# Two chained attention layers with two expert layers on 8 cores: the first router's logits of batches 1 to 3 by heads out of the attention units

## The chip, the cores and the metric

One Trainium2 chip, all 8 cores. Each core computes 256 of the 2048 rows of the output and nothing is exchanged between cores. The metric is the device time of the slowest core in microseconds (us), the median of several runs.

## The reference, cut to what matters

`x` is (4, 512, 128), the context (4, 154, 96). Four layers follow each other, each added to `x`:

1. cross attention over the context, 16 heads of 8 (softmax, then `Wo`);
2. a mixture of 8 experts: each token goes to the one expert with the largest logit, and an expert takes at most 256 tokens in the order of the tokens;
3. cross attention with 8 heads of 64;
4. a mixture of 16 experts of which 4 are taken, with a shared expert.

```python
logits = xt @ wg                        # wg: 128 x 8, xt: layer norm of x after layer 1
idx = argmax(softmax(logits))
mask = one_hot(idx, 8)
locations = cumsum(mask, axis=0) - mask # over all 2048 tokens
mask = mask * (locations < 256)
```

Because of the running count, a core must know the choice of every token ahead of its own. So every core computes the first attention for all four batches, though it keeps the result of its 256 rows alone; of the other tokens only the choice of an expert is wanted, the place of the largest of 8 logits.

## The kernel before, in words

A core orders the batches so that its own comes first (batch 0) and its own 256 rows are the first two tiles of 128 of it. The first attention runs in 8 jobs: job k is batch k // 2 and half k % 2 of the heads, 8 heads each. The order of the work is written by hand as a table of beats. TensorE (PE), VectorE (DVE) and ScalarE (ACT) each loop over `for beat in range(FIRST_BEAT, LAST_BEAT + 1)` and do at each beat what the tables at lines 69 to 93 put there. Job k begins at beat 10 k; each of its 10 beats has one tile of scores (`score`, L777, bank 4 or 5) and one exponential (`exp`, L520). Beats below 0 prepare: rows are normalised and transposed, queries, keys and values computed. Between beats the engines meet through semaphores; each engine takes its instructions in order.

For every job PE further computes, two jobs ahead, the largest score of each query and head (`maximum`, 8 times two products, L763, banks 2, 3 and 6, 7, reduced by DVE at L1209), turns these maxima (`maxima_turn`, L811, bank 0, called MISC); ACT negates them into `negm` (L549) and SP sends them by DMA (L351) into the stacked queries `asked`, from which the scores of the job read them. After the exponentials come three units (`unit`, L790, four products each) that multiply the weights by the values `v` and collect 8 heads times 9 columns (8 values and a sum) in bank 1. ACT copies that out (`oT`, L555), PE turns it back (`values_turn`, L818), and DVE divides by the sums (`normalise`, L1220 and L1224) into `ao0`, a half per job.

After each odd job a batch is complete, and the choice is made for it: PE turns `ao0` (`attended_turn`, L828), ACT copies it to `aoT0` (L560), PE multiplies `xr` (the batch's rows, transposed) by `wgc` (the centred router weights, L837) and `aoT0` by `wogc` (which is `Wo` times `wgc`, L840) in one sum, ACT copies the logits to `lgs` (L565), PE turns them (L931), and DVE finds the largest and marks it in `mkr` (`first_choice`, L1236 to L1241). These steps stand at beats 15 to 20 of the odd jobs (`ATT_TURN` to `ROUTE`). For batch 0 `aoT0` also gives the output of the core's own rows (`OWN_OUT`).

The values of a batch come from `values_in` on PE (L695, in two halves of 4 products with a window of the context each) and `values_in` on ACT (L492): for batches 0, 1 and 2 ahead of beat 0 (`VALUES_AT`, banks 5, 4, 5), for batch 3 at beats 57 and 58 (bank 0).

The core's own rows go through their own layer norm and router at beats 63 to 71 (`OWN_TURN` L864, `OWN_LOGIT` L944, the choice on DVE at L1288 to L1305, `OWN_HOT` L950), and then the experts: the mask is spread over partitions (`spread`, L847), DVE multiplies (`mxr`, L1309), PE multiplies by the experts' weights (L966, `EXPERT_MM`). `places` (L854) counts the tokens of the other batches from `mkr`; it needs every choice, that of batch 3 last (`LAST_PLACES`, beat 91). Then follow the keys of the second attention (`keys1` L725, `fold1` L738), the second attention (L1001 to L1047) and the second expert layer (to L1429).

## Time and profile before

| | |
|---|---|
| median of 3 runs | 156.26 us (155.2 to 156.64) |
| the profiled execution | 156.15 us |
| span of its cores, first to last instruction | 150.7 to 153.2 us |
| PE busy | 139.6 us, 91% of the span |
| DVE, ACT, POOL busy | 103.4, 86.3, 34.4 us |

The span runs from the first to the last instruction of a core; the time of the execution is 2.95 us longer than the span of its slowest core. A line number such as L777 is the line of the kernel before that issued an instruction. A product of four-byte numbers stands in the trace as two instructions, a transpose as one.

### The profile page before, as it was taken

The page shows a single profiled execution, that of the slowest core. Times are in us where ns is not written, and L with a number is a line of the kernel's source. Part 1 is how long each engine was busy: PE and PEld are TensorE (multiplying, and loading weights), DVE is VectorE, ACT ScalarE, POOL GpSimd, SP SyncE. Part 2 cuts the span into 40 slices and gives each one's busy share as a digit, 9 for nine tenths or more (in the row PEclk, how much of TensorE's full clock was granted, in tenths as well). Part 3 has the DMA queues.
Part 4 walks back from the last instruction along what each step waited for, and adds up shares of the span by engine and source line. Part 5 has one row for each costly group of instructions (what it writes and reads, how often), then busy time and mean ns, then how long its engine had stood idle before and what let it go on. Part 6 is the DMA issues. An engine that isn't in the chain of part 4 may idle for free.

```text
span 152.9 us, 2725 instructions; the slowest of 8 cores (150.7 to 153.2 us)
## 1 busy us (share of the span) xinstructions
PE 139.6 (91%) x943; PEld 79.3 (52%) x943; DVE 103.4 (68%) x300; ACT 86.3 (56%) x189; POOL 34.4 (22%) x42
## 2 busy tenths in 40 slices
PE   6899998779898989999799998999999999999892
PEld 1643857233442443444244635233497689977791
DVE  4698779867866866969769742436465586364892
ACT  3359434566666756846567557787130588326920
POOL 5639983973002920001000000000000300001000
PEclk9999999999999999999999999999999999999999
DMA  4861215321394582050220260000000000000001
GB/s 89 185 219 36 69 30 130 84 69 34 81 266 157 151 216 110 0 166 0 62 104 0 51 239 4 4 0 0 0 0 4 0 0 0 4 0 0 2 0 34
DMA packets 7552, 9.95 MB, mean 65 GB/s; under 512 B 2060, under 2 KB 6148, under 8 KB 7412
## 3 DMA queue, kind: packets, MB, share of 16 engines
q1 hardware_dynamic: 6980, 9.33, 21.7%
q10 hardware_dynamic: 560, 0.46, 1.2%
q8 instruction: 7, 0.11, 0.3%
q14 instruction: 5, 0.04, 0.1%
HBM read 8.06 MB, written 1.67 MB: 64 GB/s over the span
## 4 chain that ended last, share of the span: by engine, by line
PE 62%; DMA 14%; DVE 10%; SPq 5%; ACT 3%; issue 3%; POOL 1%; DVEq 0%; ACTq 0%
PE banks L790 13%; PE banks L777 9%; PE banks L763 6%; DMA k_parts<-kp 4%; DMA asked<-negm 4%; DVE mx L1209 3%; PE banks L1092 3%; PE banks L1027 3%; PE banks L1001 3%; PE banks L1121 2%; PE banks L966 2%; SPq L355 2%; DMA wkv<-w_kv 2%; DMA asked<-q_parts 2%; PE banks L828 2%
## 5 line engine op out<-in xcount | busy, mean ns | idle before, releaser
L1209 DVE TENSOR_REDUCE mx<-banks 128x4 f32<-128x616 f32 x64 | 48.7, 795 | 16.9 <-PE banks L763 16.8
L520 ACT ACTIVATE pt<-banks 128x512 f32<-128x512 f32 x80 | 45.2, 593 | 20.1 <-PE banks L777 19.9
L777 PE MATMUL banks<-asked,keys 128*128 128x512 f16 x80 | 29.9, 383 | 1.8 <-DMA asked<-negm 1.1
L763 PE MATMUL banks<-keys,asked 128*128 128x308 f16 x128 | 27.1, 296 | 2.3 <-DVE mx L1209 1.3
L790 PE MATMUL banks<-pt,v 128*32 128x512 f32 x192 | 25.6, 605 | 0.0
L777 PEld LDWEIGHTS banks<-asked,keys 128*128 128x128 f16 x80 | 8.0, 102 | 22.1 <-ACT pt L520 14.9
L434 POOL TENSOR_TENSOR rstd<-ve,consts_f 128x2 f32<-128x2 f32 x3 | 2.2, 720 | 74.1 <-DVE ve L1157 57.9
L763 PEld LDWEIGHTS banks<-keys,asked 128*128 128x128 f16 x128 | 11.6, 100 | 13.0 <-DVE mx L1209 4.0
L403 POOL TENSOR_SCALAR xn<-xs,mv,rstd 128x128 f32<-128x128 f32 x12 | 9.4, 797 | 0.3
L555 ACT ACTIVATE oT<-banks 128x512 f32<-128x512 f32 x8 | 4.8, 597 | 8.1 <-PE banks L790 8.1
L651 PE MATMUL banks<-zeros 128*128 128x512 bf16 x24 | 8.1, 481 | 1.2 <-DVE zeros L1172 1.2
L431 POOL TENSOR_SCALAR xr<-xr,w_first_s 128x2048 f32<-128x2048 f32 x1 | 5.4, 5448 | 13.1 <-DMA xr<-xT 13.1
L695 PEld LDWEIGHTS banks<-wkv,ctx_wide 112*128 112x128 f32 x64 | 7.8, 192 | 0.3
L695 PE MATMUL banks<-wkv,ctx_wide 112*128 112x36 f32 x64 | 7.8, 270 | 0.0
L790 PEld LDWEIGHTS banks<-pt,v 128*32 128x32 f32 x192 | 3.8, 108 | 6.2 <-issue 3.8
L1309 DVE TENSOR_TENSOR mxr<-banks,lnT 128x256 f32<-128x256 f32 x8 | 3.3, 421 | 5.5 <-PE banks L847 5.3
L818 PE MATMUL banks<-consts_f,oT 128*128 128x128 f32 x32 | 4.9, 276 | 0.3 <-ACT oT L555 0.2
L395 POOL TENSOR_TENSOR rstd<-ve,consts_f 128x4 f32<-128x4 f32 x4 | 4.1, 1022 | 4.4 <-DVE ve L1157 4.3
L651 PEld LDWEIGHTS banks<-zeros 128*128 128x128 bf16 x24 | 2.8, 118 | 4.4 <-issue 2.2
L1152 DVE BATCH_NORM_STATS2 st<-xs 128x6 f32<-128x128 f32 x20 | 4.4, 279 | 0.8 <-DMA xs<-x 0.8
L966 PE MATMUL banks<-w_late_s,mxr 128*128 128x128 f32 x32 | 4.9, 288 | 0.0
L1027 PE MATMUL banks<-v,pt 128*128 128x130 f32 (+1 forms) x40 | 4.8, 270 | 0.0
(211 smaller groups left out, 217.9 us busy)
## 6 DMA issues: line engine op xcount, KB each, us to landing
w_late_s<-w_late SPq DMA_DIRECT2D x4, 596.0 KB, 4.6
q_parts<-qp SPq DMA_DIRECT2D x9, 128.0 KB, 2.3
asked<-q_parts SPq DMA_DIRECT2D x6, 192.0 KB, 3.0
xs<-x SPq DMA_DIRECT2D x4, 256.0 KB, 7.9
xr<-xT SPq DMA_DIRECT2D x1, 1024.0 KB, 7.2
consts_b<-const_b SPq DMA_DIRECT2D x1, 608.0 KB
wkv<-w_kv SPq DMA_DIRECT2D x1, 451.5 KB
k_parts<-kp SPq DMA_DIRECT2D x3, 115.5 KB
```

The costliest lines, as they stand in the source:

```text
L403: g.tensor_scalar(xn[:, b, i, :], xs[:, t, :], mv[:, t, 0:1], rstd[:, t:t + 1], ALU.subtract, ALU.mult).then_inc(s["ln_xnp"], 1)
L431: g.tensor_scalar(xr[:], xr[:], bo0c, None, ALU.add).then_inc(s["xr_bias"], 1)
L520: a.activation(pt0[:, t % PT, :], ps[SCORES[t % 2]], ACT.Exp, scale=SCALE0).then_inc(s["a_exp"], 1)
L651: mm(ps[bank], zeros[:, 0:P], zeros[:], start=True, stop=True)
L695: last = mm(ps[VALUES_BANK[b]][:, w * n:(w + 1) * n], ctx_wide[:, b, WINDOW_AT[w]:WINDOW_AT[w] + P], wv0[:, WINDOWS[w][1]], start=True, st ...
L763: last = mm(ps[MAXIMA[t % 2] + r][:, 0:2 * NK], qst[:, b, g, i * P:(i + 1) * P], kst[:, key_at(b, g), r * 2 * NK:(r + 1) * 2 * NK], start= ...
L777: mm(ps[SCORES[t % 2]], kst[:, key_at(b, g), j * P:(j + 1) * P], qst[:, b, g, :], start=True, stop=True).then_inc(s["a_s"], 1)
L790: last = mm(ps[VALUES][c:c + VW, :], v0[:, k // 2, 2 * (k % 2) + g, 2 * ENTRY[j, z]:2 * ENTRY[j, z] + 2] .rearrange("p a w -> p (a w)"), p ...
L818: last = transpose(ps[VALUES][:, q * P:(q + 1) * P], oT[:, k % 2, q * P:(q + 1) * P], ident)
L966: last = mm(ps[6 + q][:, 0:D], mxr[:, e, q * P:(q + 1) * P], weT[:, e, :], start=False, stop=(e == E0 - 1))
L1027: last = mm(ps[g][:, f * (HD1 + 1):(f + w) * (HD1 + 1)].rearrange("p (w d) -> p w d", w=w), pt1[:, i, c * P:(c + 1) * P], v1[:, WINDOW[j]: ...
L1209: v.reduce_max(mx[:, k % 2, :, m % 2, m // 2].rearrange("p (r a) -> p r a", r=2), banks[:, at:at + 2, 0:2 * NK].rearrange("p r (a k) -> p ...
```

## The change

For batches 1 to 3 the values are replaced. Where a head had its 8 values `Wv`, it now has the 8 numbers `Wv` times that head's rows of `Wo wgc`: its share in the 8 logits. The attention units then give, per head, 8 shares of the logits in the place of 8 values, and the sum over the 16 heads is the attention's part of the logits, already with the tokens on the partitions. So `attended_turn`, the copy to `aoT0`, the product with `wogc`, the copy to `lgs` and the turn back go for these three batches; batch 0, whose attended values are wanted, keeps them.

- `FOLD_HEADS` (beat 0, DVE) copies the value weights to `wvr` and lays `wogc` out by heads in `blk`; `FOLD_VALUES` (beat 2, PE) multiplies `wvT` by `blk` in bank 1; `FOLD_IN` (beat 3, DVE) copies the result over the values in `wvr`.
- The values of batches 1 and 2 therefore can't be computed ahead of beat 0: they move to beats 10, 11 and 20, 21, those of batch 3 from 57, 58 to 39, 40, all in bank 0.
- The rows' part of the logits of all three batches is computed at once: 12 products at beat 45 (`ROWS_LOGITS`), a copy on ACT (46), three turns (47), a copy to `rows_lg` (48).
- DVE sums the heads of each job from job 2 on (`heads_sum`, into `part` or `sums`, right behind `normalise`), adds `rows_lg` to the first half (`rows_base`) and that to the second half (`chosen`), and makes the choice from `chosen` in place of the bank. The choices stand at beats 30, 50, 68 and 85 (before: 30, 50, 70 and 90).
- The own rows' layer norm, logits and choice move up (turn at 51, logits at 56, choice on DVE at 64, `OWN_HOT` at 67), through bank 0; the spreads begin at 69, the products of the experts at 78, `keys1` at 77 with banks 2 and 3 in place of 4 and 5; `PLACES` is at 84, `LAST_PLACES` at 86 (before: 91).
- The constants in `consts_b` are loaded one job earlier; `w_first` grows by 112 columns (`wvT`), the late constants by 16 (`heads`). Some semaphores are merged. `aoT1` shares its memory with `xn`.

```diff
-VALUES_AT = {(0, 0): -17, (0, 1): -16, (1, 0): -12, (1, 1): -11, (2, 0): -6, (2, 1): -4, (3, 0): 57, (3, 1): 58}
-VALUES_IN = {0: -15, 1: -10, 2: -3, 3: 60}
+VALUES_AT = {(0, 0): -17, (0, 1): -16, (1, 0): 10, (1, 1): 11, (2, 0): 20, (2, 1): 21, (3, 0): 39, (3, 1): 40}
+VALUES_IN = {0: -15, 1: 12, 2: 22, 3: 41}
+FOLD_HEADS, FOLD_VALUES, FOLD_IN = 0, 2, 3
+ROWS_LOGITS, ROWS_OUT, ROWS_TURN, ROWS_IN = 45, 46, 47, 48
+BASE_AT, ROUTE_AT = {49: 1, 55: 2, 75: 3}, {30: 0, 50: 1, 68: 2, 85: 3}
...
@@ PE @@
                     if b == 1:
-                        pe.wait_ge(s["qd_low2"], 1)
+                        pe.wait_ge(s["v_rows"], 1)
+                        pe.wait_ge(s["q0_lo"], 2)
                     if b == 2:
-                        pe.wait_ge(s["v0_in"], 2)
+                        pe.wait_ge(s["q0_lo"], 3)
                     if b == 3:
-                        pe.wait_ge(s["a_neg"], 7)
+                        pe.wait_ge(s["r0"], 1)
...
+                if beat == ROWS_LOGITS:
+                    pe.wait_ge(s["a_neg"], 6)
+                    for b in range(1, B):
+                        last = logits_x(b, (b - 1) * P)
+                    last.then_inc(s["a_lg"], 1)
+                if beat == ROWS_TURN:
+                    pe.wait_ge(s["a_lgs"], 2)
+                    for b in range(B - 1):
+                        last = transpose(ps[MISC][:, b * P:(b + 1) * P], lgs[:, b * P:(b + 1) * P], ident)
+                    last.then_inc(s["a_lgT"], 1)
+                if beat == FOLD_VALUES:
+                    pe.wait_ge(s["v_blk"], 2)
+                    mm(ps[VALUES][0:CR, 0:H0 * E0], wvT, blk[:].rearrange("p h e -> p (h e)"), start=True, stop=True)\
+                        .then_inc(s["wogc_ps"], 1)
...
                 if beat == OWN_HOT:
-                    pe.wait_ge(s["ld_tail"], 48)
+                    pe.wait_ge(s["a_mx"], MG * JOBS)
+                    pe.wait_ge(s["ld_cb"], 16)
                     pe.wait_ge(s["b_mk"], 1)
...
@@ DVE @@
+            def heads_sum(k):
+
+                dve.wait_ge(s["a_nrm"], k + 1)
+                half = ao0[:, :, D // 2 * (k % 2):D // 2 * (k % 2 + 1)].rearrange("p q (a e) -> p q e a", e=E0)
+                v.tensor_reduce((sums if k % 2 else part)[:], half, AX, ALU.add).then_inc(s["a_sum"], 1)
+
+            def rows_base(b):
+                dve.wait_ge(s["a_sum"], 2 * b - 1)
+                dve.wait_ge(s["x_in"], 1)
+                c(tt(base[:], part[:], rows_lg[:, QT * (b - 1):QT * b, :], ALU.add))
...
-                dve.wait_ge(s["a_lgT"], b + 1)
-                lg = ps[MISC][:, 0:P].rearrange("p (t e) -> p t e", t=QT)[:, :, 0:E0]
+                if b == 0:
+                    dve.wait_ge(s["a_lgT"], 1)
+                    lg = ps[MISC][:, 0:P].rearrange("p (t e) -> p t e", t=QT)[:, :, 0:E0]
+                else:
+                    dve.wait_ge(s["a_sum"], 2 * b)
+                    c(tt(chosen[:], sums[:], base[:], ALU.add))
+                    lg = chosen[:]
```

On PE, job 1's beats 10 to 12, where the values of batch 1 come in (`banks<-wvr,ctx_wide`; scores are `banks<-asked,keys`, maxima `banks<-keys,asked`, units `banks<-pt,v`). Before:

```order
L777 MATMUL banks<-asked,keys 128x512
L763 MATMUL banks<-keys,asked 128x308 x2
L777 MATMUL banks<-asked,keys 128x512
L763 MATMUL banks<-keys,asked 128x308 x2
L790 MATMUL banks<-pt,v 32x512 x4
L777 MATMUL banks<-asked,keys 128x512
L763 MATMUL banks<-keys,asked 128x308 x4
```

Now:

```order
L796 MATMUL banks<-asked,keys 128x512
L782 MATMUL banks<-keys,asked 128x308 x2
L714 MATMUL banks<-wvr,ctx_wide 128x36 x4
L796 MATMUL banks<-asked,keys 128x512
L782 MATMUL banks<-keys,asked 128x308 x2
L714 MATMUL banks<-wvr,ctx_wide 128x36 x4
L811 MATMUL banks<-pt,v 32x512 x4
```

Two halves of four products stand in the two beats ahead of job 0's last unit; the same two rows come in again one job later, for batch 2.

On PE, the end of job 7, from the turn of its values (`banks<-consts_f,oT`) on: the products of the experts (`banks<-w_late_s,mxr`), the places (`banks<-mko,consts_b` and `banks<-mkr,consts_b`) and, before, the logits of batch 3 (`banks<-consts_f,ao` to `banks<-consts_f,lgs`) and the keys of the second attention (`banks<-ctx_wide,wkv`). Before:

```order
L818 MATMUL banks<-consts_f,oT 128x128 x4
L725 MATMUL banks<-ctx_wide,wkv 128x154 x4
L828 MATMUL banks<-consts_f,ao 128x128 x4
L966 MATMUL banks<-w_late_s,mxr 128x128 x2
L973 MATMUL banks<-mko,consts_b 128x16
L974 MATMUL banks<-mko,consts_b 128x8
L854 MATMUL banks<-mkr,consts_b 128x16 x12
L837 MATMUL banks<-xr,wgc 32x128 x4
L840 MATMUL banks<-aoT,wogc 32x128 x4
L966 MATMUL banks<-w_late_s,mxr 128x128 x2
L931 MATMUL banks<-consts_f,lgs 128x128
L966 MATMUL banks<-w_late_s,mxr 128x128 x4
```

Now:

```order
L841 MATMUL banks<-consts_f,oT 128x128 x4
L1005 MATMUL banks<-w_late_s,mxr 128x128 x4
L1012 MATMUL banks<-mko,consts_b 128x16
L1013 MATMUL banks<-mko,consts_b 128x8
L878 MATMUL banks<-mkr,consts_b 128x16 x12
L1005 MATMUL banks<-w_late_s,mxr 128x128 x6
L878 MATMUL banks<-mkr,consts_b 128x16 x4
```

The turn of `ao`, the two products of the logits and the turn of `lgs` are gone from between the products of the experts; `keys1` (L725) has moved ahead of the last units.

On DVE, job 5's end, from the division (`ao<-banks,rec`) on. Before:

```order
L1224 TENSOR_TENSOR ao<-banks,rec 128x4x64
L1288 TENSOR_REDUCE col<-banks 128x2
L1289 TENSOR_TENSOR lsh<-banks,col 128x2x8
L1293 TENSOR_REDUCE col<-lex 128x2
L1294 RECIPROCAL col<-col 128x2
L1295 TENSOR_TENSOR own_pin<-lex,col 128x2x8
```

Now:

```order
L1265 TENSOR_TENSOR ao<-banks,rec 128x4x64
L1272 TENSOR_REDUCE sums<-ao 128x32
L1366 TENSOR_REDUCE col<-lex 128x2
L1367 RECIPROCAL col<-col 128x2
L1368 TENSOR_TENSOR own_pin<-lex,col 128x2x8
```

The sum of the heads stands behind the division; the own logits' two steps (L1288, L1289) were taken some beats earlier, so the own choice starts right behind it.

## Rows read from the trace of the kernel before

**Rows 1.** Spans of three cores and their mean granted clock:

```profile
core 0: 153.2 us, clock 0.989
core 1: 150.7 us, clock 1.000
core 2: 152.7 us, clock 1.000
```

**Rows 2.** The page's busy time, share of the span, instructions:

```profile
PE 139.6 (91%) x943; PEld 79.3 (52%) x943; DVE 103.4 (68%) x300; ACT 86.3 (56%) x189; POOL 34.4 (22%) x42
```

**Rows 3.** Timeline, PE of core 2: start, duration, instructions [idle before, releaser]:

```profile
28.00 0.39 PE L777 MATMUL banks<-asked,keys 128*128 128x512 f16 x1 [0.24 <-DMA asked<-negm]
...
31.81 0.44 PE L763 MATMUL banks<-keys,asked 128*128 128x308 f16 x2 [0.78 <-DMA asked<-q_parts]
```

**Rows 4.** Core 0's windows: stretch, length, five engines' busy time, PE clock, DMA:

```profile
28.00:29.00 1.00, 0.48 (x2) 0.21 (x3) 0.74 (x2) 0.00 (x0) 1.00 (x2) 0.50 0.48 128
...
31.00:32.00 1.00, 0.84 (x4) 0.19 (x2) 1.00 (x5) 0.95 (x2) 0.36 (x6) 0.96 0.91 310
```

**Rows 5.** Timeline, PE of core 0, batch 3's values in jobs 5 and 6:

```profile
86.31 0.98 PE L695 MATMUL banks<-wkv,ctx_wide 112*128 112x36 f32 x8
87.12 0.39 PE L777 MATMUL banks<-asked,keys 128*128 128x512 f16 x1
```

**Rows 6.** Timeline, PE of core 0, batch 1's logits:

```profile
74.31 0.66 PE L828 MATMUL banks<-consts_f,ao 128*128 128x128 f32 x4 [0.96 <-DVE ao L1224]
74.81 0.38 PE L777 MATMUL banks<-asked,keys 128*128 128x512 f16 x1
...
76.96 0.42 PE L837 MATMUL banks<-xr,wgc 128*32 128x128 f32 x8
77.20 0.40 PE L840 MATMUL banks<-aoT,wogc 128*32 128x128 f32 x8
77.54 0.39 PE L777 MATMUL banks<-asked,keys 128*128 128x512 f16 x1
...
79.33 0.33 PE L931 MATMUL banks<-consts_f,lgs 128*128 128x128 f32 x1
79.50 0.38 PE L777 MATMUL banks<-asked,keys 128*128 128x512 f16 x1
```

**Rows 7.** Timeline, PE of core 0, two later waits of the choices:

```profile
94.55 0.63 PE L828 MATMUL banks<-consts_f,ao 128*128 128x128 f32 x4 [0.60 <-DVE ao L1224]
...
117.80 0.26 PE L854 MATMUL banks<-mkr,consts_b 128*128 128x16 bf16 x4 [0.38 <-DVE mkr L1241]
```

**Rows 8.** Timeline, DVE of core 0, the last batch's division and choice:

```profile
113.28 0.42 DVE L1224 TENSOR_TENSOR ao<-banks,rec 128x256 f32<-128x256 f32 x1
...
116.63 0.19 DVE L1236 TENSOR_REDUCE top<-banks 128x4 f32<-128x32 f32 x1 [1.02 <-PE banks L931]
...
117.55 0.19 DVE L1241 SCALAR_TENSOR_TENSOR mkr<-pout,consts_f 128x32 bf16<-128x32 f32 x1
```

**Rows 9.** Timeline, core 0, around beat 10: PE, then DVE:

```profile
38.63 0.43 PE L763 MATMUL banks<-keys,asked 128*128 128x308 f16 x2
38.90 0.38 PE L777 MATMUL banks<-asked,keys 128*128 128x512 f16 x1
...
38.45 0.74 DVE L1169 SCALAR_TENSOR_TENSOR qp<-banks,w_first_s,qp 128x512 f16<-128x512 f32 x1
```

**Rows 10.** Timeline, ACT of core 0: job 5's maxima negated, the own rows copied:

```profile
73.40 0.25 ACT L549 ACTIVATE negm<-banks 32x128 f16<-32x128 f32 x1
...
94.36 0.36 ACT L568 ACTIVATE lnT<-banks 128x256 f32<-128x256 f32 x1
```

**Rows 11.** Timeline, DVE of core 0, the choice of the own rows:

```profile
97.84 0.17 DVE L1293 TENSOR_REDUCE col<-lex 128x2 f32<-128x16 f32 x1 [1.90 <-ACT lex L571]
...
99.48 0.17 DVE L1304 TENSOR_SCALAR mko<-own_pout 128x16 bf16<-128x16 f32 x1
```

**Rows 12.** The page's group of DVE's maxima: busy, mean ns, idle before, releaser:

```profile
L1209 DVE TENSOR_REDUCE mx<-banks 128x4 f32<-128x616 f32 x64 | 48.7, 795 | 16.9 <-PE banks L763 16.8
```

More of the change, by code:

```diff
@@ L82 @@
 KEYS_BANK = 7
-VALUES_BANK = (5, 4, 5, 0)
+VALUES_BANK = (5, 0, 0, 0)
 ROUTER_IN, ROUTER_FOLD = -5, -3
@@ L236, in build @@
         wgc, wogc = sb("wgc", [P, 32]), sb("wogc", [P, 32])
-        lgs = sb("lgs", [P, P])
+        lgs = sb("lgs", [P, (B - 1) * P])
+        blk, wvr = sb("blk", [P, H0, E0]), sb("wvr", [CR, H0 * VS])
+        part, sums = sb("part", [P, QT, E0]), sb("sums", [P, QT, E0])
+        base, chosen = sb("base", [P, QT, E0]), sb("chosen", [P, QT, E0])
+        rows_lg = sb("rows_lg", [P, (B - 1) * QT, E0])
         pout = sb("pout", [P, QT, E0])
@@ L449, in _ @@
             act.dma_start(wf[:, wf_first:], w_first[:, wf_first:]).then_inc(s["ld_wf"], 16)
-            act.wait_ge(s["zeros"], 1)
-            a.activation(lgs[:], zeros[:, 0:P], ACT.Exp)
+            act.wait_ge(s["cleared"], 1)
+            a.activation(lgs[:, 0:P], zeros[:, 0:P], ACT.Exp)
             act.wait_ge(s["ld_cf0"], 16)
@@ L829, in attended_turn, with logits_x, logits @@
                 last.then_inc(s["a_at"], 1)
-            def logits(b):
-                pe.wait_ge(s["a_ate"], b + 1)
-                if b == 0:
-                    pe.wait_ge(s["xr_bias"], 1)
+            def logits_x(b, first):
                 for q in range(QT):
-                    mm(ps[MISC][32 * q:32 * q + 32, 0:P], wgc[:], xr[:, (QT * b + q) * P:(QT * b + q + 1) * P],
-                       start=True, stop=False)
+                    last = mm(ps[MISC][32 * q:32 * q + 32, first:first + P], wgc[:],
+                              xr[:, (QT * b + q) * P:(QT * b + q + 1) * P], start=True, stop=(b > 0))
+                return last
+            def logits():
+                pe.wait_ge(s["a_ate"], 1)
+                pe.wait_ge(s["xr_bias"], 1)
+                logits_x(0, 0)
                 for q in range(QT):
@@ L1257, in _ @@
                     normalise(k)
-                if (k := job_at(beat, ROUTE)) is not None and k % 2:
-                    first_choice(k // 2)
+                    if k > 1:
+                        heads_sum(k)
+                if beat in BASE_AT:
+                    rows_base(BASE_AT[beat])
+                if beat in ROUTE_AT:
+                    first_choice(ROUTE_AT[beat])
+                if beat == FOLD_HEADS:
+                    dve.wait_ge(s["ld_cf"], 16)
+                    dve.wait_ge(s["wgc_in"], 2)
+                    v.tensor_copy(wvr[:], wkv[:, D:]).then_inc(s["v_blk"], 1)
+                    tt(blk[:], wogc[:, 0:E0].unsqueeze(1).broadcast_to([P, H0, E0]),
+                       heads.unsqueeze(2).broadcast_to([P, H0, E0]), ALU.mult).then_inc(s["v_blk"], 1)
+                if beat == FOLD_IN:
+                    dve.wait_ge(s["v_blk"], 1)
+                    dve.wait_ge(s["wogc_ps"], 2)
+                    v.tensor_copy(wvr[:].rearrange("c (a g w) -> c a g w", a=GH, w=VS)[:, :, :, 0:E0],
+                                  ps[VALUES][0:CR, 0:H0 * E0].rearrange("c (g a e) -> c a g e", g=NG0, e=E0))\
+                        .then_inc(s["v_rows"], 1)
                 for k, m in maxima_at(beat):
@@ L1447, in _constants @@
     order = _token_tiles(core)
+    for h in range(H0):
+        cf[HD0 * h:HD0 * (h + 1), at["heads"].start + h] = 1
     cf[:, at["prior"]] = [t < min(order[:OT]) for t in order]
```

152 lines of the change are left out of this document (84 added, 68 removed).

## The prediction

> **What bounds the kernel now.** I read the list of cores first, then the page's busy times, then the timelines of PE, DVE and ACT side by side. Six cores have spans of 152.3 to 153.2 us, two of 150.7 and 150.9; three of the eight are shown [rows 1]. PE is busy for 91% of the span and no other engine for more than 68% [rows 2]. The timeline shows why that share is to be believed here: from job 0's middle to the last of the places nearly every PE instruction starts when the one ahead has issued, and PE's own idle time is a handful of waits of 0.2 to 1 us. In the first beats it is different. A core that sets the time waits there for two DMAs: the negated maxima at beat 0, 0.24 us, and the stacked queries at beat 5, 0.78 us [rows 3]. These hang on SP's chain of DMAs, not on PE. So PE work taken out ahead of beat 5 is worth nothing on such a core, and PE work put in behind it costs its full price, unless it falls into one of the waits.
>
> **The change part by part.** I price by start to start on core 0.
>
> *Values moved into the loop.* A half of a batch's values holds PE from 86.31 to 87.12, 0.81 us [rows 5]. Batches 1 and 2 come from ahead of beat 0, where PE waits anyway, into beats 10, 11, 20 and 21: 4 x 0.81 = +3.2 us. Batch 3 only moves inside the loop: 0.
>
> *Logits taken out.* Per batch the turn of `ao` takes 74.31 to 74.81, the two products 76.96 to 77.54, the turn of `lgs` 79.33 to 79.50: 0.50 + 0.58 + 0.17 = 1.25 us [rows 6]. Three batches: -3.75 us. The third lies behind the loop, but PE is full there too.
>
> *Logits put in.* The rows' part takes 0.24 a batch (76.96 to 77.20), so 0.72 at beat 45, and 0.1 for the change of tile that the second product showed (0.34 against 0.24). The three turns cost at most three times the single one, 0.51, at least three quarters of the four in the turn of `ao`, 0.37 [rows 6]; I take 0.4, since they follow each other as those four do. Together +1.2 us. `FOLD_VALUES` is one product of 128 columns; four such need 0.24 to 0.34 here [rows 6], so it is at most 0.3, and it stands at beat 2, under the wait of 0.78 [rows 3]: 0, and +0.3 where that cover is gone.
>
> *Waits taken out.* PE waits for `ao` 0.96 and 0.60 us ahead of the turns of batches 1 and 2, and 0.38 for the last choice [rows 6, 7]: -1.9 us. The long chain of the last batch, from the end of `ao` at 113.70 to `top` at 116.63 [rows 8], looks like 2.9 us to gain. It isn't: PE fills it with products of the experts and stands idle for 0.38 only. What replaces it on DVE (a sum of heads, `chosen`, then the 1.1 us from `top` to `mkr`) is some 1.8 us, and PE has the five remaining expert products and the places to do meanwhile, so PE stays late and not DVE.
>
> *Waits put in.* Behind each waiting instruction stand PE's scores, hence ACT's exponentials and everything else.
> (a) Beat 10: the values of batch 1 use bank 0, which the low half of the queries must have left. PE arrives at 38.90; DVE has finished that half at 38.45 + 0.74 = 39.19 [rows 9]: +0.3.
> (b) Beat 45: the rows' logits wait for the maxima of job 5 to be negated. PE was there at 74.31 - 0.96 = 73.35 [rows 6]; ACT ends at 73.40 + 0.25 = 73.65 [rows 10]: 0.3, and something for the step from engine to engine, so 0.3 to 0.5; I take +0.4. Part of the 0.96 comes back so.
> (c) Beat 53: the turn of the maxima waits for ACT's copy of the own rows, which ACT has in the middle of its exponentials. Between 0 and the copy's own 0.36 [rows 10]; I take +0.25, nearer to the row.
> (d) Beat 67: `OWN_HOT` waits for the own choice, 97.84 to 99.65, so 1.8 us [rows 11], and this now starts behind `ao` and the new sum. How much of it PE can fill with scores and a unit no row of before shows: between 0 and 0.96, PE's longest wait for DVE in rows 6; I take +0.3, since PE waited for this choice before the change too.
> (e) Beats 73 to 76: the spreads wait for `mxr` on DVE, and now a sum of heads (0.42, below) and `base` (0.19) come in between: 0 to 0.6; I take +0.4.
> Sum: 0.3 + 0.4 + 0.25 + 0.3 + 0.4 = +1.65; with each at its bound 0 and +2.6.
>
> *DVE.* Six sums of heads over 256 numbers: between 0.42, what the division over 256 takes [rows 8], and 0.80, a maximum over 616 [rows 12]; I take 0.42. With three `base` and three `chosen` of 0.19 (`top` and `mkr` have that size [rows 8]) DVE gets 3.7 us more. Ahead of its 64 maxima it waits for PE by 16.8 us in all, 2.1 a job [rows 12], so I count 0 on the path beyond (d) and (e). The Trainium skill ("VectorE: DVE Perf Modes", Rules for kernel authors) speaks against such a sum: a reduce runs at one element a cycle whatever its type and is the op to keep off a hot path. By the page's 0.96 GHz its 256 elements would be an estimated 0.27 us and a fixed part, which is not above what I take. The rule would make the sum another one only if DVE were the path, by the price in rival 3.
>
> *Sum.* +3.2 + 1.2 - 3.75 - 1.9 + 1.65 = +0.4 us, with cancelling terms of 3 us each. The profiled execution took 156.15 us, 0.11 less than the median of the runs shown; I keep what lies around the span as it is. 156.15 + 0.4 = 156.5 us.
>
> **The rivals.** About 1%, 1.6 us, is what a measurement of this kernel can tell from no change.
>
> 1. *The new waits don't arise.* The values now stand between two maxima, so DVE, which trails PE there, catches up (at beat 40 its layer norm of the own rows would run under 0.8 us of values), and `ao`, the choice and `mxr` come earlier against PE. For it: DVE waits for PE ahead of many maxima. Against: the chains of (b) and (d) begin on PE itself. Without the 1.65 us, and with half of that 0.8 gained: 156.5 - 2.05 = 154.4 us.
> 2. *The clock.* Core 0 ran at a granted clock of 0.50 from 28 us on (1.2 GHz), after a stretch in which PE had been waiting, and was back at 0.96 of full speed by 31 to 32 us [rows 4]; core 2, at 1.000 over the run, did not fall [rows 1]. The change takes 3.2 us of PE work out of just that stretch, so it may fall on all cores and earlier. The fold at half speed no longer fits under the wait at beat 5, and each us of half clock behind that wait costs 0.5 us of lost work. If it lasts for 3 us behind it, +1.5 and 0.3 for the fold: 158.3 us. Against: core 0's low stretch ended about where its wait for the DMAs did, and its span is only 0.5 us above core 2's, which began waiting too and kept its clock. The Trainium skill has the rule behind this ("TensorE: Matmul & The Clock Gate", What's actually happening): half speed is the default and only activity lifts it. By that rule a quieter start makes this rival likelier; core 0's rows agree with it.
> 3. *DVE becomes the bound.* In jobs 2 to 5 DVE's chain of maxima, division and sum paces PE, since a maximum's bank is wanted again two maxima later. At half of the added 3.7 us on the path: +1.85, 158.3 us; all of it 160.2. For it: two of PE's three removed waits were for DVE [rows 6, 7]. Against: its 68% [rows 2].
> 4. *The start gets shorter after all,* so that the change takes work from the path where it seems to take it from a wait. Core 1's span is 2.0 to 2.5 us shorter than the other two [rows 1]; if the slow cores made up half of 2.0, the time would be 155.5 us. Against: the DMA waits of rows 3.
>
> **How the numbers follow.** Forecast 0.44, rival 4 0.05 (both within 1%), rival 1 0.28 (faster), rival 2 0.10 and rival 3 0.13 (slower). That gives faster 0.28, same 0.49, slower 0.23. The forecast's own range has all of (a) to (e) at 0 at one end, 154.9 us, and at their upper bounds with the turns at 0.51 at the other, 157.6 us. The range for 8 in 10 takes rival 1 with 1.0 us below it and the milder forms of rivals 2 and 3: 153.4 to 158.4 us; all of DVE's work on the path lies outside.
>
> **What would show it.** Right: beat 0 at about 28 us on the slow cores as before, values in the loop at 0.8 us a half, no turn of `ao` after batch 0, PE about as busy as before from 32 us to the places, and waits of 0.3 to 0.6 us at beats 10, 45 and 67. Wrong: an earlier beat 5 (rival 4), no PE waits at those beats and a time under 154.7 us (rival 1), a granted clock of 0.5 well behind 32 us on most cores (rival 2), or PE waiting for DVE's maxima by more than before in jobs 2 to 5 (rival 3).

## The result, and the profile after

The changed kernel took 156.88 us (median of 20 executions, 155.79 to 157.41), the kernel before 155.92 on the same chip (median of 20). Ratio 1.0057, 95% interval 1.0037 to 1.0077: some 0.9 us slower, which is real and within 1%. Run again later it took 157.07 against 156.29 us, ratio 1.0045 (1.0018 to 1.0072). The ratios leave out the few executions in which the cores of a die ran at a lower clock and took longer (up to 175 us); the medians include them.

The spans moved more than the time, as the list of cores after shows beside [rows 1]:

```profile
core 0: 155.3 us, clock 0.978
core 1: 153.6 us, clock 0.989
core 2: 154.8 us, clock 0.978
```

In the later comparison the mean of all cores' spans rose by 1.6 us (152.44 to 154.04) and the mean longest span by 1.3 us (153.89 to 155.22), but the time by 0.8. The difference lies outside the spans: the time of the changed kernel is 1.75 to 1.87 us above its longest span in every execution there, that of the kernel before 1.74 to 3.40. So I read the two halves of a span by themselves from here on: *the start* up to the score of beat 6, and *the loop and the rest* from that score to the end of the span.

| eight cores of the profiled execution | beat 0, mean | beat 0 to 6, mean | beat 6 to the end, median (range) |
|---|---|---|---|
| before | 27.68 | 4.51 | 119.84 (119.78 to 120.62) |
| after | 27.53 | 5.28 | 121.34 (121.30 to 121.38) |

So 1.5 us are lost behind beat 6 (1.3 by the mean of the cores) and 0.8 ahead of it. The second half is the same on all cores after, within 0.1 us; before, it differs by 0.8, because three cores wait once more there, for the DMA of the negated maxima at the first score of job 2 (beat 20). Core 3 of the kernel before:

```profile
48.71 0.39 PE L777 MATMUL banks<-asked,keys 128*128 128x512 f16 x1 [0.73 <-DMA asked<-negm]
```

In the profiles here this wait is on one to three of the eight cores of each kernel without the values of batches 1 and 2 in the loop (0.19 to 1.31 us), and on no core of those with them in it. So the moved values also cover a wait, on some cores, that the forecast did not have.

PE's busy time, beside [rows 2], hides what is lost in the start, since work at half clock counts as busy:

```profile
PE 141.3 (91%) x909; PEld 79.4 (51%) x909; DVE 108.9 (70%) x315; ACT 85.0 (55%) x185; POOL 34.6 (22%) x42
```

*The start.* PE of core 2, answering to [rows 3]: start, duration, instructions, in brackets the idle time before and who ended it.

```profile
25.67 0.44 PE L782 MATMUL banks<-keys,asked 128*128 128x308 f16 x2 [1.35 <-DVE mx L1248]
...
28.07 0.61 PE L796 MATMUL banks<-asked,keys 128*128 128x512 f16 x1 [1.00 <-DMA asked<-negm]
...
30.35 0.63 PE L968 MATMUL banks<-blk,w_first_s 128*112 128x128 f32 x2
...
32.50 0.67 PE L782 MATMUL banks<-keys,asked 128*128 128x308 f16 x2
...
33.45 0.38 PE L796 MATMUL banks<-asked,keys 128*128 128x512 f16 x1
```

Beat 0 comes at 28.07, as before (28.00), behind a longer wait. But a score takes 0.61 instead of 0.39, the wait of 0.78 for the stacked queries at beat 5 is gone because PE itself gets there late, and the score of beat 6 starts 0.9 us later than in the profile before (33.45 against 32.52 there). The windows of core 0 show the clock, answering to [rows 4]. Behind each stretch and its length stand the busy times of PE, its weight loads, DVE, ACT and POOL; the last column but two is the granted clock. One stretch before:

```profile
25.00:26.00 1.00, 1.00 (x12) 0.97 (x11) 0.93 (x8) 0.18 (x1) 0.00 (x0) 1.00 0.74 200
```

And after:

```profile
25.00:26.00 1.00, 0.12 (x1) 0.11 (x2) 1.00 (x3) 0.00 (x0) 0.80 (x1) 1.00 0.78 165
...
27.00:28.00 1.00, 0.25 (x2) 0.00 (x0) 1.00 (x4) 0.00 (x0) 1.00 (x3) 0.55 0.22 66
...
32.00:33.00 1.00, 0.95 (x4) 0.39 (x4) 0.61 (x6) 0.96 (x4) 0.48 (x1) 0.50 0.00 0
...
34.00:35.00 1.00, 1.00 (x12) 0.29 (x10) 0.52 (x2) 0.86 (x2) 1.00 (x2) 1.00 0.04 8
```

In the stretch from 25 us PE had been busy throughout, with values among the rest; now it was busy for 0.12 of it, waiting for a maximum on DVE (1.35 us, the first row of core 2 above; core 0 has the same). Soon after 27 us the clock fell to 0.50 (1.2 GHz), and it stayed there until between 33 and 34 us. All eight cores show such a stretch (clock 0.978 to 0.989 over the run); before, two did, and core 0, one of them, was back at full clock soon after 31 us.

*The loop.* PE's waits from 33 us to 125 us on core 0, the answer to [rows 6, 7]: who waits, for whom, total, times, longest.

```profile
PE banks L990 <- DVE mko L1377: 0.8, 1, 0.8
PE banks L849 <- ACT negm L562: 0.4, 1, 0.4
...
PE banks L796 <- DVE ao L1265: 0.4, 2, 0.2
...
PE banks L855 <- ACT negm L562: 0.4, 1, 0.4
PE banks L834 <- ACT lnT L585: 0.3, 1, 0.3
PE banks L878 <- DVE mkr L1298: 0.3, 1, 0.3
PE banks L714 <- DVE qp L1208: 0.3, 1, 0.3
```

L990 is `OWN_HOT`, L849 the one turn of `ao` that is left, L855 the rows' logits, L834 the turn of the maxima behind the own copy, L878 the last places, L714 the values. The values themselves, in beats 10 and 11 on core 0 (answering to [rows 5, 9]):

```profile
39.85 1.05 PE L714 MATMUL banks<-wvr,ctx_wide 112*128 112x36 f32 x8 [0.29 <-DVE qp L1208]
40.73 0.39 PE L796 MATMUL banks<-asked,keys 128*128 128x512 f16 x1
...
41.22 0.98 PE L714 MATMUL banks<-wvr,ctx_wide 112*128 112x36 f32 x8
42.13 0.64 PE L811 MATMUL banks<-pt,v 128*32 128x512 f32 x4
```

A half holds PE for 0.88 and 0.91 us, not 0.81. And the last choice, DVE then PE of core 0 (answering to [rows 8]):

```profile
117.16 0.42 DVE L1265 TENSOR_TENSOR ao<-banks,rec 128x256 f32<-128x256 f32 x1
117.62 0.61 DVE L1272 TENSOR_REDUCE sums<-ao 128x32 f32<-128x256 f32 x1
...
119.45 0.19 DVE L1298 SCALAR_TENSOR_TENSOR mkr<-pout,consts_f 128x32 bf16<-128x32 f32 x1
...
119.70 0.26 PE L878 MATMUL banks<-mkr,consts_b 128*128 128x16 bf16 x4 [0.30 <-DVE mkr L1298]
```

From the end of `ao` (117.58) to the end of `mkr` (119.64) are 2.06 us, the sum alone 0.61, and PE waits 0.30 for it. DVE's maxima show no new bound (answering to [rows 12]): their idle time for PE even rose.

```profile
L1248 DVE TENSOR_REDUCE mx<-banks 128x4 f32<-128x616 f32 x64 | 49.1, 796 | 18.3 <-PE banks L782 18.1
```

### The profile page after: what moved, and what is told of

Same layout as the page of the kernel before. It is cut to its first block, busy times and chain, and to the rows that moved or that the text cites. A ratio compares the mean times of both kernels' runs of the same rounds, so it can differ in the third digit from the quotient of the medians.

```text
span 155.3 us, 2669 instructions; the slowest of 8 cores (152.8 to 155.3 us)
## 1 busy us (share of the span) xinstructions
PE 141.3 (91%) x909; PEld 79.4 (51%) x909; DVE 108.9 (70%) x315; ACT 85.0 (55%) x185; POOL 34.6 (22%) x42
## 4 chain that ended last, share of the span: by engine, by line
PE 65%; DVE 14%; DMA 8%; SPq 4%; issue 4%; ACT 3%; POOL 1%; DVEq 0%; ACTq 0%
PE banks L811 13%; PE banks L796 10%; PE banks L782 6%; DVE mx L1248 5%; DMA k_parts<-kp 4%; PE banks L714 3%; PE banks L1131 3%; PE banks L1066 3%; PE banks L1040 3%; PE banks L1160 2%; DMA wkv<-w_kv 2%; SPq L364 2%; PE banks L841 2%; PE banks L668 2%; PE banks L675 2%
## 5 line engine op out<-in xcount | busy, mean ns | idle before, releaser
L533 ACT ACTIVATE pt<-banks 128x512 f32<-128x512 f32 x80 | 45.7, 596 | 23.2 <-PE banks L796 22.8
L796 PE MATMUL banks<-asked,keys 128*128 128x512 f16 x80 | 31.8, 401 | 1.7 <-DMA asked<-negm 0.9
L782 PE MATMUL banks<-keys,asked 128*128 128x308 f16 x128 | 28.0, 303 | 2.6 <-DVE mx L1248 2.5
L668 PE MATMUL banks<-zeros 128*128 128x512 bf16 x24 | 8.6, 506 | 1.2 <-DVE zeros L1211 1.2
L714 PEld LDWEIGHTS banks<-wvr,ctx_wide 112*128 112x128 f32 x48 | 5.9, 191 | 1.3 <-issue 0.6
L714 PE MATMUL banks<-wvr,ctx_wide 112*128 112x36 f32 x48 | 6.1, 272 | 0.4 <-DVE qp L1208 0.3
L1259 DVE RECIPROCAL rec<-banks 128x32 f32<-128x32 f32 x8 | 2.8, 351 | 3.2 <-PE banks L841 3.2
L1005 PEld LDWEIGHTS banks<-w_late_s,mxr 128*128 128x128 f32 x32 | 4.0, 191 | 1.7 <-issue 1.7
```

The costliest lines, as they stand in the source:

```text
L533: a.activation(pt0[:, t % PT, :], ps[SCORES[t % 2]], ACT.Exp, scale=SCALE0).then_inc(s["a_exp"], 1)
L668: mm(ps[bank], zeros[:, 0:P], zeros[:], start=True, stop=True)
L714: last = mm(ps[VALUES_BANK[b]][:, w * n:(w + 1) * n], ctx_wide[:, b, WINDOW_AT[w]:WINDOW_AT[w] + P], weights[:, WINDOWS[w][1]], start=True ...
L782: last = mm(ps[MAXIMA[t % 2] + r][:, 0:2 * NK], qst[:, b, g, i * P:(i + 1) * P], kst[:, key_at(b, g), r * 2 * NK:(r + 1) * 2 * NK], start= ...
L796: mm(ps[SCORES[t % 2]], kst[:, key_at(b, g), j * P:(j + 1) * P], qst[:, b, g, :], start=True, stop=True).then_inc(s["a_s"], 1)
```

## The experiments

Three theories stood against each other. Theory 1: my sum, PE's work and waits, the clock nothing. Theory 2: the emptier start lets the clock fall, and that costs. Theory 3: DVE's sums of heads are on the path. (Theory 4, quoted once below, is rival 4: the old start was on the path.) All ratios are to the kernel before on the same chip, with 95% intervals; the last three columns are as in the table above, from one profiled execution each.

| kernel | time, before (us) | ratio | beat 0 | 0 to 6 | 6 to end |
|---|---|---|---|---|---|
| warm start | 155.98, 156.00 | 1.0017 (0.9983 to 1.0051) | 27.38 | 4.62 | 121.34 |
| warm, light | 156.64, 156.38 | 1.0024 (0.9998 to 1.0049) | 27.89 | 4.39 | 121.32 |
| before, quiet start | 155.24, 156.00 | 0.9961 (0.9929 to 0.9994) | 26.93 | 4.93 | 119.85 |
| values back | 153.52, 156.00 | 0.9842 (0.9802 to 0.9882) | 27.66 | 4.50 | 117.59 |
| small sums | 156.18, 156.00 | 1.0016 (0.9989 to 1.0044) | 27.61 | 5.41 | 120.46 |
| sums contiguous | 157.33, 156.38 | 1.0061 (1.0023 to 1.0099) | 27.82 | 5.11 | 121.52 |
| own choice's turn later | 157.23, 156.38 | 1.0053 (1.0027 to 1.0079) | 27.88 | 5.12 | 121.16 |
| own choice first | 156.40, 156.29 | 1.0004 (0.9976 to 1.0032) | 27.63 | 5.12 | 120.79 |
| changed, again | 157.07, 156.29 | 1.0045 (1.0018 to 1.0072) | 27.66 | 5.12 | 121.35 |
| early fold | 153.77, 156.38 | 0.9833 (0.9800 to 0.9866) | 28.08 | 4.45 | 117.55 |
| early fold, choice first | 153.33, 156.29 | 0.9792 (0.9752 to 0.9832) | 28.13 | 4.41 | 117.11 |
| the same, turned in PSUM | 153.09, 156.61 | 0.9776 (0.9733 to 0.9820) | 28.26 | 4.26 | 116.74 |

**The clock: warm start.**

```diff
+WARM_AT, WARM = (-12, -11, -6, -4), 4
...
+                if beat in WARM_AT:
+                    pe.wait_ge(s["qd_low2"], 1)
+                    stay_awake(4, WARM)
```

> The changed kernel, with four products of zeros (512 columns each) put at each of the beats -12, -11, -6 and -4, where the halves of the values of batches 1 and 2 stood before: PE gets back the work of the start, and nothing else changes. Theory 1 (my sum: the moved values and the new waits cost what PE's work costs, the clock nothing): 156.9 us as the changed kernel, give or take 0.3. Theory 2 (the emptier start lets the clock fall on all cores, and that costs the 0.5 to 0.9 us by which core 0 loses ground between beat 0 and beat 6): the granted clock is back at 0.99 or more on six cores at least, beat 0 to beat 6 is shorter by 0.5 to 0.9 us, and the time is 156.0 to 156.4 us, that is the kernel before within 0.3%.

Measured: the clock is 0.997 to 1.000 on seven cores (the eighth's low stretch lies at 11 to 14 us, far ahead of beat 0), and beat 0 to beat 6 is back at 4.62 us, with beat 6 to the end unchanged. PE of core 2, beside its rows after:

```profile
26.40 0.38 PE L797 MATMUL banks<-asked,keys 128*128 128x512 f16 x1
...
27.81 0.38 PE L972 MATMUL banks<-blk,w_first_s 128*112 128x128 f32 x2
...
30.92 0.38 PE L797 MATMUL banks<-asked,keys 128*128 128x512 f16 x1
```

Four of the products take 0.86 us from start to start, so 3.4 us of useless work made the kernel no slower; by the ratios it is 0.3 to 0.4% faster, but their intervals overlap. The 4.62 against 5.28 and 5.12 us from beat 0 to 6 leave less doubt. Theory 2 holds for the start; theory 1's "the clock nothing" falls.

**The clock: warm, light.**

```diff
-WARM_AT, WARM = (-12, -11, -6, -4), 4
+WARM_AT, WARM = (-4, -1), 4
```

> The changed kernel, with four products of zeros at each of the beats -4 and -1 alone, where PE stands idle for 1.35 us (for DVE's maximum) and about 0.9 us (for the DMA of the negated maxima) in the changed kernel: half the work of the earlier run with warm products, all of it inside waits. Theory 2 (clock): beat 0 to beat 6 is 4.5 us instead of 5.3 on most cores, beat 0 no later than in the changed kernel, the clock at 0.99 or more, 155.9 to 156.2 us. If only work spread over the whole start holds the clock up: clock 0.98 as in the changed kernel, 156.8 us.

Measured: clock 0.997 to 1.000 on all cores, beat 0 to 6 4.39 us, ratio 1.0024. Over all executions the granted clock is below 0.995 on 96 to 98% of the cores of the changed kernel, on 5% and 9% of the cores of the two warm versions and on 27 to 36% in the kernel before. The clock does what theory 2 said with half the work, though the time is 0.4 us above the band it gave, on a chip where the kernel before stood 0.4 us higher too. Beat 0 came at 27.89, 0.2 to 0.4 later than in the profiles of the changed kernel; one execution doesn't tell whether the products or the DMAs did that.

**The clock and the work of the start: before, quiet.**

```diff
-                                 ACT.Copy).then_inc(s["v0_in"], 1)
+                                 ACT.Exp if b in (1, 2) else ACT.Copy).then_inc(s["v0_in"], 1)
...
+                if b in (1, 2):
+                    if half == 1:
+                        mm(ps[VALUES_BANK[b]], zeros[:, 0:P], zeros[:], start=True, stop=True).then_inc(s["v0_ps"], 1)
+                    return
```

> The kernel before, with the values of batches 1 and 2 left out: one product of zeros of 512 columns a batch stands for the two halves, so PE has some 2.8 us less to do between beats -12 and -4 and the loop is as before; the eviction takes exponentials of the zeros, so that the divisors are not zero. Theory 1 (that work lies beside a wait for DMAs, and the clock costs nothing): 155.9 us, within 0.3 of the kernel before, with the waits for DMAs at beats 0 and 5 still there. Theory 2 (clock): all or most cores fall to half clock ahead of beat 0, and the time is 0.5 to 0.9 us longer: 156.5 to 156.8 us. Theory 4 (the start was on the path): 1 us or more shorter, 154.9 us.

Measured: the clock falls on seven cores, as theory 2 said (0.974 to 0.989), and beat 0 to 6 takes 0.4 us more, but beat 0 comes 0.75 us earlier and the time falls by 0.4%. So both theories missed: the values that stood in the start did cost something there, some 0.3 us net of the clock by beat 6 (26.93 + 4.93 against 27.68 + 4.51), and the mean of all spans over the runs says the same (151.95 against 152.29). The price that I put on them, nothing, was a little low; theory 4's full microsecond is out.

**The price of the moved values: values back.**

```diff
-VALUES_AT = {(0, 0): -17, (0, 1): -16, (1, 0): 10, (1, 1): 11, (2, 0): 20, (2, 1): 21, (3, 0): 39, (3, 1): 40}
+VALUES_AT = {(0, 0): -17, (0, 1): -16, (1, 0): -12, (1, 1): -11, (2, 0): -6, (2, 1): -4, (3, 0): 39, (3, 1): 40}
...
-                weights = wv0 if b == 0 else wvr[:].rearrange("c (a n) -> c a n", a=GH)
+                weights = wv0 if b < 3 else wvr[:].rearrange("c (a n) -> c a n", a=GH)
```

> The changed kernel, with the values of batches 1 and 2 back at beats -12, -11, -6 and -4 in their old banks. They are made with the plain value weights, since the folded ones don't exist yet there, so the router's share of batches 1 and 2 from the attention units is left out; every other instruction stays, the sums of heads too. Theory 1 (a half costs 0.8 to 0.9 us in the loop and nothing ahead of beat 5): 3.2 to 3.5 us less than the changed kernel, less a few tenths of waits that open instead: 153.4 to 153.9 us. If the waits behind only open by what is taken out (DVE paces the jobs): 155.5 us or more. Theory 2 adds up to 0.8 us of gain at the start: down to 152.7 us, with the clock at 0.99 on most cores.

Measured: 153.52 us; beat 6 to the end 117.6, so 3.8 us less than the changed kernel, above the 3.5 that theory 1 had at most, with the time in its band. The four halves are 0.88, 0.91, 0.83 and 0.90 us in the changed kernel (start to start on core 0), 3.5 together. Another 0.4 lies in the maxima and scores of the loop, which take that much less without the values among them (core 6, start to start: 14.30 to 14.03 and 19.57 to 19.46 us). PE's waits behind beat 6 stay nearly the same in sum (4.32 to 4.38 us there): the 0.29 ahead of the first half is gone, 0.15 and 0.17 opened at two other places. On three other cores the wait at beat 20 is back (0.19 to 0.69). So the loss of the changed kernel behind beat 6, and more, is this one term; all the rest of the change gains 2.2 us there (119.8 to 117.6).

**DVE's sums: small sums.**

```diff
-                v.tensor_reduce((sums if k % 2 else part)[:], half, AX, ALU.add)
+                v.tensor_reduce((sums if k % 2 else part)[:], half[:, :, :, 0:1], AX, ALU.add)
```

> The changed kernel, with each of the six sums of heads on DVE taken over one head instead of eight: 32 numbers read instead of 256, so the other seven heads are left out of the logits of batches 1 to 3. Six sums of 0.62 us shrink to some 0.2. Theory 3 (DVE's sums are on the path by more than I counted, through the own choice, the divisions ahead of a unit and the last choice): 1.0 to 2.0 us less than the changed kernel, 154.9 to 155.9 us. Theory 1 (only the wait at the own choice, 0.77, and that at the last places, 0.30, shorten, each by the 0.4 of one sum at most): 0.4 to 0.7 us less, 156.2 to 156.5 us.

Measured: sums of 0.19 us, beat 6 to the end 0.9 us shorter, 156.18 us: at the lower edge of theory 1, above theory 3 in time, between the two in the loop. The wait at `OWN_HOT` fell from 0.77 to 0.32 on core 0, that at the last places from 0.30 to none.

**DVE's sums: own choice first.**

```diff
                     normalise(k)
-                    if k > 1:
+                    if k > 1 and beat != OWN_CHOICE:
                         heads_sum(k)
...
                         ALU.is_equal, ALU.mult).then_inc(s["b_mg"], 1)
+                    heads_sum(5)
```

> The changed kernel, with one sum of heads moved on DVE: that of job 5 stands behind the own choice instead of ahead of it. DVE does the same work. The run with small sums was shorter by 0.85 us from beat 6 to the end. If two of the six sums are on the path, that of job 5 ahead of the own choice and that of job 7 ahead of the last choice: the wait ahead of the turn of the own choice falls from 0.77 to some 0.2 to 0.3, that at the last places stays at 0.30, beat 6 to the end is 120.8 to 120.95 us against 121.35, and the time 156.3 to 156.6 us. If the sums cost by DVE's total of work: no change, 121.3 us and 156.9 us.

Measured: 120.79 us from beat 6 to the end, 0.55 less, with DVE's work the same; 156.40 us. PE of core 0 no longer waits for the own choice at all, where I had expected 0.2 to 0.3 to be left:

```profile
99.05 0.27 PE L990 MATMUL banks<-consts_b,mko 128*8 128x128 bf16 x2
```

That settles theory 3 in a narrower form: single sums are on the path, not DVE's total. For that of job 5 this run shows it. For that of job 7 the wait at the last places does: it is gone with the small sums, and again in the last version below, whose sums are 0.2 us shorter. **The turn one beat later** instead:

```diff
-    37, 40, 42, 51, 52, 56, 58, 59, 64, 67, 68
-EXPERT_IN, EXPERT_BIAS, EXPERT_MM = 69, 77, (78, 80, 82, 84, 84, 85, 85, 85)
-KEYS1, PLACES, LAST_PLACES, CENTRE1 = 77, 84, 86, 78
+    37, 40, 42, 51, 52, 56, 58, 59, 64, 68, 69
+EXPERT_IN, EXPERT_BIAS, EXPERT_MM = 70, 78, (79, 80, 82, 84, 84, 85, 85, 85)
+KEYS1, PLACES, LAST_PLACES, CENTRE1 = 78, 84, 86, 79
```

> The changed kernel, with the turn of the own choice one beat later (beat 68 instead of 67), and its eviction, the spreads, the bias and first product of the experts, the keys of the second attention and the centring each one beat later too. It tests the term that I called (d): PE waits there 0.77 us for DVE, and a beat holds about 1 us of other PE work. If that wait is simply lost time: beat 6 to the end shrinks by 0.5 to 0.77 us, to 120.6 to 120.85 us, and the time to 156.1 to 156.4 us. If DVE's chain paces that stretch: the wait comes back at the spreads or at the last places, beat 6 to the end stays at 121.2 to 121.5 us and the time at 156.9 us.

Measured: 0.2 us less behind beat 6, the wait 0.55 instead of 0.77. Neither expectation: a beat later fills only a part of a wait whose end is DVE's.

**Why a sum takes 0.62: sums contiguous.**

```diff
-                tt(ao0[:, :, D // 2 * h:D // 2 * (h + 1)].rearrange("p q (a d) -> p q a d", d=HD0), o[:, :, :, 0:HD0],
+                half = ao0[:, :, D // 2 * h:D // 2 * (h + 1)]
+                tt(half.rearrange("p q (a d) -> p q a d", d=HD0) if k < 2 else half.rearrange("p q (d a) -> p q a d", d=HD0),
+                   o[:, :, :, 0:HD0],
...
-                half = ao0[:, :, D // 2 * (k % 2):D // 2 * (k % 2 + 1)].rearrange("p q (a e) -> p q e a", e=E0)
+                half = ao0[:, :, D // 2 * (k % 2):D // 2 * (k % 2 + 1)].rearrange("p q (e a) -> p q e a", e=E0)
```

> The changed kernel, with the divided values of jobs 2 to 7 stored so that the eight numbers that one sum of heads adds lie next to each other (the division writes with a stride instead of the sum reading with one). It tells why a sum of 256 numbers takes 0.62 us where I took 0.42. If the stride of the reads is it: sums of 0.40 to 0.45 us, the division unchanged at 0.42, and beat 6 to the end shorter by 0.2 to 0.4 us. If it is the instruction's form: sums stay at 0.6, and the time is as the changed kernel's, 156.9 us; if the strided writes cost, the division gets longer instead.

Measured, by groups of DVE's instructions (busy us, mean ns, idle before), in the changed kernel and then in this one:

```profile
L1265 DVE TENSOR_TENSOR ao<-banks,rec 128x256 f32<-128x256 f32 x8 | 3.4, 425 | 0.3
...
L1272 DVE TENSOR_REDUCE part<-ao 128x32 f32<-128x256 f32 x3 | 1.9, 623 | 0.1
```

```profile
L1266 DVE TENSOR_TENSOR ao<-banks,rec 128x256 f32<-128x256 f32 x8 | 4.6, 573 | 0.3
...
L1274 DVE TENSOR_REDUCE part<-ao 128x32 f32<-128x256 f32 x3 | 1.3, 420 | 0.1
```

The sums fall to 0.42, the value that I had taken, and the division grows: 573 over eight with two of them unchanged at 425 makes (8 x 573 - 2 x 425) / 6 = 622 ns for the six that write with a stride. The 0.2 us only changed sides, and the loop got 0.2 longer. I put that down to the division standing ahead of a unit, which no run tests by itself.

**A version that beats both: early fold.** The values have to be in the start, and the fold ahead of them.

```diff
+VALUES_AT = {(0, 0): -17, (0, 1): -16, (1, 0): -6, (1, 1): -5, (2, 0): -4, (2, 1): -3, (3, 0): 39, (3, 1): 40}
...
+FOLD_HEADS, FOLD_VALUES, FOLD_IN = -9, -8, -8
...
+VALUES_BANK = (5, 5, 4, 0)
+ROUTER_IN, ROUTER_FOLD = -15, -11
...
-                    mm(ps[1][:, 0:E0], center, wg, start=True, stop=True)
+                    mm(ps[4][:, 0:E0], center, wg, start=True, stop=True)
```

> The changed kernel, with the fold of the router's weights into the value weights made ahead of the loop instead of in it (centring and product with the output weights at beats -15 and -11, the fold at -8, in a bank that is free there; the copy of the value weights on GpSimd, the eviction of the fold on ACT), so that the values of batches 1 and 2, folded, stand at beats -6 to -3 and out of the loop. The output is the reference's. Theory 1 (the loss of the changed kernel is the price of 3.2 to 3.8 us of PE work put into the loop, and the start has room for it): from beat 6 to the end as in the run with the values back, 117.5 us on every core against 121.35 for the changed kernel and 119.8 before; clock at 0.99 to 1.00; 153.0 to 153.9 us, 1.3 to 2% faster than the kernel before. Rival (the start has no room: the fold's chain over four engines makes the negated maxima or the values late): beat 0 comes 1 us or more later than 27.7 on the mean of the cores, and the time is 154.5 us or more.

Measured: 153.77 us, 1.7% faster than before, and 117.55 us from beat 6 to the end. The start of PE on core 0: the fold's product at 21.89, then the folded values from 23.22 on, where the changed kernel stood idle for 1.35 us.

```profile
21.89 0.38 PE L973 MATMUL banks<-blk,w_first_s 128*112 128x128 f32 x2
...
23.22 1.87 PE L721 MATMUL banks<-wvr,ctx_wide 112*128 112x36 f32 x16
...
28.07 0.38 PE L803 MATMUL banks<-asked,keys 128*128 128x512 f16 x1
```

The rival was partly right: beat 0 is 0.4 us later on the mean (28.08 against 27.66), which the 3.8 us outweigh. With **the own choice first** in it as well:

> The kernel with the early fold, with the sum of job 5 behind the own choice as in the run beside it; the output is the reference's. By the sum of the two: beat 6 to the end 117.0 to 117.2 us, 153.2 to 153.5 us, 2% faster than the kernel before. If the two gains are one and the same wait: 117.5 us and 153.8 us as with the early fold alone.

Measured: 153.33 us, 117.11 us behind beat 6 (116.94 to 116.98 on the three quietest cores). The two gains add up: 0.4 us by the medians, 0.5 on the quietest cores.

**The same, turned in PSUM.** The stride moved from SBUF to the PSUM side of the division.

```diff
+                    tt(half.rearrange("p q (d a) -> p q d a", d=HD0),
+                       o[:, :, :, 0:HD0].rearrange("p q a d -> p q d a"),
+                       rec0[:].unsqueeze(2).broadcast_to([P, QT, HD0, H0 // 2]), ALU.mult)
```

> The kernel with the early fold and the sum of job 5 behind the own choice, with the order of the numbers turned in the division of jobs 2 to 7: DVE walks over PSUM with a stride of 64 bytes and writes SBUF number after number, so that the sums of heads read number after number too. The output is the reference's. The run with contiguous sums showed 0.42 us for the sums and 0.2 us more for each division that wrote SBUF with a stride. If the stride costs on the SBUF side alone: divisions 0.42 and sums 0.42, some 0.2 us off the last job's chain and what else of the six is on the path, beat 6 to the end 116.5 to 116.8 us against 116.95 on the quietest cores of the run before, 153.0 to 153.3 us. If PSUM reads with a stride cost as much: divisions of 0.6 us again, sums 0.42, no gain: 116.9 to 117.1 us and 153.3 us.

```profile
L1275 DVE TENSOR_TENSOR ao<-banks,rec 128x256 f32<-128x256 f32 x6 | 2.5, 424 | 0.2
...
L1283 DVE TENSOR_REDUCE part<-ao 128x32 f32<-128x256 f32 x3 | 1.3, 420 | 0.1
```

Both at 0.42, beat 6 to the end 116.74 us, 0.2 less on the quiet cores, and the wait at the last places gone: the first expectation. The time, 153.09 us, can't tell this version from the one before it, as the intervals of their ratios overlap.

**The time around the span: changed, again.**

> The changed kernel itself, on the same chip as the two runs beside it. In the first comparison its time lay 1.80 us above its longest span in every execution, and that of the kernel before 1.75 to 3.2 above. If that belongs to the programs: 1.8 again for this one and 1.75 to 3.2 for the kernel before, a longest span 1.4 to 1.8 us above that of before, and a time 0.6 to 1.0 us above. If it was chance: the time differs by as much as the longest span does, 1.4 us or more.

Measured: as the first expectation had it, with the longest span 1.3 us above, a little under its band. It belongs to the programs. The quiet version of the kernel before lies 1.75 to 1.87 above its longest span as well, and so does the one with the values back (1.74 to 1.83), so neither the start's values nor the old logits alone make it. What it is stays open: no trace here reaches beyond the first and the last instruction of a core.

## Why the prediction came out as it did

The forecast was +0.4 us and no measurable change; measured were +0.8 to +0.9, inside the range. That is not because each step held. The price of the moved values, the wait (d) and the clock each missed by about as much as the whole forecast or more, and other misses and the time around the spans gave much of it back. That the sum came out within half a microsecond is in good part luck. (A slip besides: the upper bounds of (a) to (e) add up to 2.7 us, not 2.6, so the forecast's own range ends at 157.7.)

PE's time from beat 6 to its last instruction, on core 6 of both profiles (from each group's start to the next start, idle time taken off and counted by itself):

| term | predicted | measured |
|---|---|---|
| values (16 to 48 products) | +3.2 | +3.7 (1.62 to 5.35) |
| logits out and in | -2.55 | -2.5 |
| waits out and in | -0.25 | -0.25 (4.57 to 4.32) |
| maxima and all other groups | 0 | +0.6 |
| sum | +0.4 | +1.5 |

- **Values moved into the loop.** Right in mechanism, and the dominant term; the size was off. I took 0.81 a half from one place [rows 5], where a score follows; the four halves take 0.83 to 0.91. Batch 3's first half, whose move I put at 0, takes 1.01 in its new place, ahead of a unit. And values back shows 0.4 more in the maxima and scores, so most of the +0.6 in the table's fourth row belongs to this term too; the other 0.2 stays open. That their old place cost nothing was 0.3 us too strict, the clock taken off.
- **Logits out and in.** Right to 0.05 us.
- **Waits out.** `ao`'s two waits are gone (two of the three before, 1.56 of 2.16). "PE stays late and not DVE" at the last choice missed: it still costs 0.30 of the 0.38, since the sum takes 0.61 of DVE's 2.06 us where I had 0.42 of 1.8.
- **Waits in.** (a) 0.29 for 0.3, (b) 0.35 for 0.4, (c) 0.31 for 0.25: right. (d) was mis-sized, 0.77 for 0.3. (e) is not there, 0 for 0.4. The sum of the waits came out right because (d) and (e) nearly cancel and because smaller waits that I had not named went (0.15, 0.20 and 0.18 us), against the 0.30 that stayed and a new one of 0.21.
- **DVE at 0 beyond (d) and (e).** Of the 0.9 us that the small sums gave back, 0.55 is the sum ahead of the own choice, which is (d) again. The other 0.3, the sum ahead of the last choice, I had at 0. Each sum took 0.62 where I had 0.42. The Trainium skill ("VectorE: DVE Perf Modes", Rules for kernel authors) advises to reconsider a reduction on a hot path. These two places are such a path, and there the advice holds; as an instruction the reduction is not slow here, 0.42 us at unit stride like a division of as many numbers. Rival 3 as I drew it, DVE pacing the maxima of jobs 2 to 5, did not come.
- **`FOLD_VALUES` at 0.** The cover was gone, as rival 2 had it, and the fold ran at half clock (0.43 to the next start, 30.35 to 30.78 on core 2).
- **The clock.** My forecast had nothing for it and rival 2 a tenth of the chance. It came, on all cores, and cost 0.6 to 0.8 us from beat 0 to beat 6, which either warm run gave back; not rival 2's 1.8. That rival put 3 us of half clock behind the wait at beat 5; the low stretch ended between 29.6 and 33.9 us, and the slower products first used up waits that stood there before, on core 2 0.30 us for DVE and the 0.78 for the DMA. The Trainium skill's rule ("TensorE: Matmul & The Clock Gate", What's actually happening) has half speed as the default and activity as what lifts it. The runs agree: with products of zeros in the waits the clock stayed at 0.997 or above on all eight cores.
- **"I keep what lies around the span."** Wrong: 2.95 us in the profiled execution of before (156.15 less 153.2), 1.84 in that of after (157.14 less 155.3). In the later comparison it gave back about half a microsecond, and so hid a part of the other misses.
- **Rivals 1 and 4** did not come: the waits arose, and beat 0 moved by 0.15 us on the mean of the cores. Of rival 4's idea the quiet start shows a small part, the 0.3 us above.

## What to carry to other kernels

Work on an engine that waits can be nearly free and hold that engine's clock up: before moving it out of a quiet stretch, price both what taking it out gives there (0.75 us at beat 0 in the quiet start, nothing clear in the changed kernel) and what the clock then costs behind it, by the rows at either level (0.4 to 0.8 us here). A move is judged by where it ends: the same fold was 0.5% slower with its values in the full loop and, computed a few microseconds earlier so that they fit the gaps of the start, 1.7% faster. A reduction that is nothing by an engine's share counts in full where a chain of that engine is what another one waits for; put it behind the chain.
